# Eight more weight tiles of the distance layer made ahead, in the first layer

**Profiler page.** One profiled execution on the slowest core, in us unless ns is written; L12 is line 12 of the kernel. 1 busy time (PEld: TensorE's weight loads), 2 busy tenths in 40 slices (PEclk: granted clock), 3 DMA queues, 4 the chain that ended last, 5 costly groups with the idle time before them and its releaser, 6 DMA issues.

```text
span 2707.0 us, 24600 instructions
## 1 busy us (share of the span) xinstructions
PE 2421.1 (89%) x7889; PEld 1147.5 (42%) x7889; DVE 1974.2 (73%) x3474; ACT 969.7 (36%) x1053; POOL 302.0 (11%) x398
## 2 busy tenths in 40 slices
PE   6999899989998999589999995678786999899994
PEld 4444344444444444344444443533334444333442
DVE  3766576657675776769999997757866662899987
ACT  3454545454545444520000004789992010000000
POOL 2000000000000000000000000000000004675240
PEclk8999999999999999789999997789888999999997
DMA  7989898979897999414344323166635888554521
GB/s 276 355 313 355 300 349 328 354 278 350 313 354 277 348 338 351 174 67 157 150 155 152 134 87 125 45 245 246 262 134 233 326 325 327 141 146 134 136 70 31
DMA packets 143185, 625.45 MB, mean 231 GB/s; under 512 B 13840, under 2 KB 43184, under 8 KB 89440
## 3 DMA queue, kind: packets, MB, share of 16 engines
q1 hardware_dynamic: 119392, 539.06, 54.2%
q0 software_dynamic: 19072, 51.38, 6.1%
q10 hardware_dynamic: 4608, 33.56, 2.9%
HBM read 522.95 MB, written 75.83 MB: 221 GB/s over the span
## 4 chain that ended last, share of the span: by engine, by line
PE 68%; DVE 13%; ACT 8%; issue 6%; DMA 3%; POOL 2%; SPq 0%; ACTq 0%; DVEq 0%; POOLq 0%
PE PS L715 32%; PE PS L821 16%; PE PS L910 8%; PE PS L888 5%; DVE OT L1771 4%; PE PS L690 2%; PE PS L700 2%; DVE R L1648 2%; DVE R L1655 2%; DVE st L1380 2%; ACT R L1182 2%; POOL V L635 1%; ACT R L1204 1%; ACT X L1071 1%; DMA VS<-R 1%
## 5 line engine op out<-in xcount | busy, mean ns | idle before, releaser
L715 PE MATMUL PS<-A,VS 128*128 128x512 f32 x2048 | 990.0, 606 | 39.0 <-DMA VS<-R 19.1
L715 PEld LDWEIGHTS PS<-A,VS 128*128 128x128 f32 x2048 | 373.7, 193 | 384.3 <-issue 361.1
L821 PE MATMUL PS<-R 128*128 128x512 f32 x1024 | 441.1, 592 | 0.0
L888 PE MATMUL PS<-A,R 128*128 128x512 fp8e4 x1536 | 340.6, 382 | 22.6 <-DVE OT L1771 21.1
L1317 DVE TENSOR_SCALAR R<-R 128x512 bf16<-128x512 bf16 x256 | 74.2, 290 | 370.8 <-ACT R L951 370.8
L951 ACT ACTIVATE R<-PS,cols 128x512 bf16<-128x512 f32 x256 | 173.6, 678 | 470.7 <-PE PS L690 470.7
L1540 DVE SCALAR_TENSOR_TENSOR R<-R,VS 128x1024 f32<-128x1024 f32 x256 | 322.7, 1280 | 17.9 <-PE PS L821 17.5
L1771 DVE TENSOR_TENSOR OT<-OT,PS 128x2048 f32<-128x2048 f32 x126 | 287.9, 2285 | 33.8 <-PE PS L888 31.2
L821 PEld LDWEIGHTS PS<-R 128*128 128x128 f32 x1024 | 193.9, 190 | 240.6 <-issue 238.4
L888 PEld LDWEIGHTS PS<-A,R 128*128 128x128 bf16 x1536 | 145.6, 98 | 217.6 <-DVE OT L1771 49.8
L1335 DVE MAX8 R<-PS 128x8 bf16<-128x128 f32 x1024 | 223.1, 281 | 0.0
(11 more groups left out here) (237 smaller groups left out, 2478.4 us busy)
## 6 DMA issues: line engine op xcount, KB each, us to landing
A<-in_adjT SPq DMA_DIRECT2D x208, 2048.0 KB, 9.5
onehot_d<-R POOLq DMA_DIRECT2D x128, 256.0 KB, 7.2
A<-s_d SPq DMA_DIRECT2D x16, 2048.0 KB, 7.6
A<-onehot_d SPq DMA_DIRECT2D x32, 1024.0 KB, 7.1
VS<-V SPq DMA_DIRECT2D x128, 128.0 KB, 7.8
s_d<-R ACTq DMA_DIRECT2D x16, 1024.0 KB, 9.3
s_d<-OT ACTq DMA_DIRECT2D x16, 1024.0 KB, 9.1
VS<-R SPq DMA_DIRECT2D x64, 128.0 KB, 10.5
```

The lines of the kernel that those rows point to most:

```text
L715: ins = pe.matmul(bank(k), VS[:, b, jj, :], A[b][:, jj * HALF + k * BANK:jj * HALF + (k + 1) * BANK], start=it == 0 and b == 0 and jj == 0 ...
L821: last = pe.matmul(agg_bank(q, k, e), Y[:, k, s, :], QA[:, n % 4, e * BANK:(e + 1) * BANK], start=s == 0, stop=s == NT - 1)
L888: last = pe.matmul(bank(4 * (g % 2) + i), OP[:, e, j, :], hot[:, k, j % HOTS, i * BANK:(i + 1) * BANK], start=e == 0, stop=e == 2)
```

**Starting point.**

| what | value |
|---|---|
| median time | 2705.34 us |
| the profiled execution: its own time / its span | 2708.88 us / 2707.0 us |
| TensorE (PE) busy | 2421.1 us (89%) |
| VectorE (DVE) busy | 1974.2 us (73%) |
| ScalarE (ACT) busy | 969.7 us (36%) |
| mean granted TensorE clock, share of full speed | 0.947 |
| HBM traffic | 221 GB/s over the span |
| load of a block of adj into A: issue to landing, median | 9.5 us, 2048 KB |
| store of a weight tile from OT: the same | 9.1 us, 1024 KB |
| first layer | from about 30 us to 1080 us |
| distance layer, products to last activation | 1743 to 2036 us |

**Task.**

```python
def _L2_gnn_ref(z, dist_matrix, W, B, mu, sigma):
    h = z @ W + B
    mask = (dist_matrix < 0.5) & ~jnp.eye(N, dtype=bool)
    r = jnp.where(mask, dist_matrix, 1.0)
    sens = jnp.exp(-(1.0 / r - 1.0 / mu[0]) ** 2 / (2.0 * sigma[0] ** 2))
    S = jnp.where(mask, sens, 0.0)
    return S @ h

x = _layernorm(x + adj @ (f2 * (adj @ (relu(adj @ (f1 * (adj @ (x @ W1)))) @ W2))))  # L0
x = _layernorm(x + attention(x, adj > 0, ...))                                       # L1
x = _layernorm(x + _L2_gnn_ref(x, adj, L2_W, L2_B, mu, sigma))                       # L2
x = _layernorm(x + graph_pool(relu(adj @ (x @ L3_W) + L3_b), adj))                   # L3
```

**Change tried.** For 8 units of the first layer (u = 0, 3, 4, 7, 9, 13, 18, 22, the list `also`) a second weight tile is made, in the memory of X, and stored in a fifth part of `s_d`. A round of the distance layer then has four tiles by A[0] and A[1], one that is loaded ready into U, and three live ones. TensorE's order in a round is tiles 0 to 3, the ready one, the live ones, and it waits for all four VS pieces first. The load of X moves from behind pass 0 to behind pass 2, after a wait for the extra stores. The sync engine's load loop of the first layer is unrolled.

```diff
--- before.py
+++ after.py
@@ -59,7 +59,7 @@
         smax_d = nc.dram_tensor("smax_d", (4 * NT, P), F32, kind="Internal").ap()
         order_d = nc.dram_tensor("order_d", (N, REST), U32, kind="Internal").ap()
         best_d = nc.dram_tensor("best_d", (N, P), F32, kind="Internal").ap()
-        s_d = nc.dram_tensor("s_d", (4 * 2 * ITERS * P, HALF), F32, kind="Internal").ap()
+        s_d = nc.dram_tensor("s_d", (5 * 2 * ITERS * P, HALF), F32, kind="Internal").ap()
         table_d = nc.dram_tensor("table_d", (N + P, P), F32, kind="Internal").ap()
 
 
...
+        wr = X[:, 0:NT // 2, :].rearrange("p t c -> p (t c)")
+        wu = X[:, NT // 2:NT, :].rearrange("p t c -> p (t c)")
+
+        def made_too(n):
+            return 4 + n % ITERS % 3
+
+        def live(n):
+            return [k for k in range(4, 8) if k != made_too(n)]
+
+        also = [u for u in range(6 * ITERS) if made_too(u) == 4 + u // (2 * ITERS)]
+
+        def live_count(n, b=3):
+            return 3 * n + sum(k // 2 <= b for k in live(n))
+
         sr = region(15232, HALF)
         ZB = region(15232 + HALF, HALF, BF16).rearrange("p (w n) -> p w n", w=2)
         xT_s = OT
@@ -357,6 +381,8 @@
                     sp.wait_ge(a_out[b], u0)
                     if units and b % 2 == 0:
                         sp.wait_ge(mk[b // 2], u0)
+                    if units and b == 2:
+                        sp.wait_ge(w_cut, sum(u < u0 for u in also))
                     if units and b == 0:
                         sp.wait_ge(s_cut, u0)
 ...
+                if units:
+                    for n in range(1, 2 * ITERS):
+                        for b in range(NBUF):
+                            j = blk(n // ITERS, n % ITERS, b ^ swap)
+                            sp.wait_ge(a_out[b], n + u0)
+                            if b % 2 == 0:
+                                sp.wait_ge(mk[b // 2], n + u0)
+                            if b == 0:
+                                sp.wait_ge(s_cut, n + u0)
+                            if b == 2 and any(u < n + u0 for u in also):
+                                sp.wait_ge(w_cut, sum(u < n + u0 for u in also))
+                            load_A(b, j, n // ITERS)
+                            load_V(b, j, v)
+                    return
                 with sp.Fori(1, 2 * ITERS) as n:
                     h = sp.snap(n // ITERS)
                     first = sp.snap((n * 8 + h * 16) % NT, max_val=NT - 8)
                     for b in range(NBUF):
                         j = sp.snap(first + 2 * (b ^ swap), max_val=NT - 2)
                         sp.wait_ge(a_out[b], n + u0)
-                        if units and b % 2 == 0:
-                            sp.wait_ge(mk[b // 2], n + u0)
-                        if units and b == 0:
-                            sp.wait_ge(s_cut, n + u0)
                         load_A(b, j, h)
                         load_V(b, j, v)
 
             for p in range(4):
                 product_loads(USES_L0 + 2 * ITERS * p, v_of(p), swapped(p), 2 * p + 2, True)
-                if p == 0:
+                if p == 2:
+                    sp.wait_ge(w_out, 16 * len(also))
                     sp.dma_start(X[:, :, :], x.rearrange("(t p) c -> p t c", p=P)).then_inc(x_in, 16)
 
...
+            s_rows = s_d.rearrange("(k n p) c -> p k n c", k=5, n=2 * ITERS)
 
             def load_live(b, n):
 
-                j = (16 * (n // ITERS) + 8 * n + 2 * b) % NT
-                load_A(b, j, n // ITERS)
+                ks = [k for k in live(n) if k // 2 == b]
+                h, first, m = n // ITERS, (16 * (n // ITERS) + 8 * n) % NT, len(ks)
+                at = ks[0] % 2 * HALF
+                sp.dma_start(A[b][:, at:at + m * HALF].rearrange("p (k n) -> p k n", k=m),
+                             adjT[(first + ks[0]) * P:(first + ks[0] + m) * P, h * HALF:(h + 1) * HALF]
+                             .rearrange("(k p) n -> p k n", p=P)).then_inc(a_in[b], 16)
+
+            def load_more(n):
+
+                r = (4 * 2 * ITERS + n) * P
+                sp.dma_start(U[:, 4 * (n % 2) + made_too(n) - 4, :], s_d[r:r + P, :]).then_inc(u_in[n % 2], 16)
 
             def load_made(b, n):
 
@@ -470,11 +516,14 @@
             load_live(2, 0)
             for w in range(2):
                 sp.wait_ge(s_out[w], 8 * USES_L2)
+            sp.wait_ge(w_out, 16 * len(also))
             for b in range(2):
                 load_made(b, 0)
...
             sp.wait_ge(x_ready, 2)
+            for n in range(2):
+                load_more(n)
...
-                    sp.wait_ge(t_made, 4 * (n - 1) + 2 * (b - 1))
+                    sp.wait_ge(t_made, live_count(n - 1, b))
                     load_live(b, n)
                 for b in range(2, 4):
                     sp.wait_ge(a_out[b], n + USES_L2)
                     load_V(b, j + 2 * b, V[:, :, :])
+                if n < 2 * ITERS - 1:
+                    load_more(n + 1)
 
 
...
                     pe.wait_ge(vs_in[b], 16 * (USES_L2 + n + 1))
-                    for m in range(8):
-                        jj, k = m // 4, m % 4
+                order = [0, 1, 2, 3, made_too(n)] + live(n)
+                for i, j in enumerate(order):
+                    b, jj = j // 2, j % 2
+                    if i == 4:
+                        pe.wait_ge(u_in[n % 2], 16 * (n // 2 + 1))
+                    if i > 4:
+                        pe.wait_ge(e_made, 3 * n + i - 4)
+                    for k in range(4):
                         at = slice(jj * HALF + k * BANK, jj * HALF + (k + 1) * BANK)
-                        live = 2 * (b - 2) + jj
-                        if b >= 2 and k == 0:
-                            pe.wait_ge(e_made, 4 * n + live + 1)
-                        rhs = A[b][:, at] if b < 2 else U[:, 4 * (n % 2) + live, k * BANK:(k + 1) * BANK]
+                        rhs = A[b][:, at] if b < 2 else U[:, 4 * (n % 2) + j - 4, k * BANK:(k + 1) * BANK]
                         ins = pe.matmul(bank(4 * h + k), VS[:, b, jj, :], rhs,
-                                        start=n % ITERS == 0 and b == 0 and jj == 0,
-                                        stop=n % ITERS == ITERS - 1 and b == NBUF - 1 and jj == 1)
-                    ins.then_inc(a_out[b], 1)
+                                        start=n % ITERS == 0 and i == 0,
+                                        stop=n % ITERS == ITERS - 1 and i == 7)
+                    if all(m // 2 != b for m in order[i + 1:]):
+                        ins.then_inc(a_out[b], 1)
...
+            def w_step(u, step):
+
+                e = also.index(u)
+                if step == 0:
+                    act.wait_ge(w_cut, e + 1)
+                    if e > 0:
+                        act.wait_ge(w_out, 16 * e)
+                    act.activation(wu, wr, ACT.Ln, bias=cols[:, 13:14]).then_inc(w_ln, 1)
+                elif step == 1:
+                    act.wait_ge(w_ln, e + 1)
+                    act.activation(wu, wu, ACT.Exp, scale=-1.0).then_inc(w_guess, 1)
+                elif step == 2:
+                    act.wait_ge(w_newton, e + 1)
+                    act.activation(wu, wu, ACT.Square, scale=cols[:, 11:12], bias=cols[:, 12:13]).then_inc(w_square, 1)
+                elif step == 3:
+                    act.wait_ge(w_square, e + 1)
+                    act.activation(wu, wu, ACT.Exp, scale=-1.0).then_inc(w_exp, 1)
+                else:
+                    act.wait_ge(w_exp, e + 1)
+                    r = (4 * 2 * ITERS + u % (2 * ITERS)) * P
+                    act.dma_start(s_d[r:r + P, :], wu).then_inc(w_out, 16)
+
...
+                        if c < 3 and u - 1 in also:
+                            w_step(u - 1, 2 + c)
+                        if c in (3, 4) and u in also:
+                            w_step(u, c - 3)
...
             def guess(k, n, step):
 
-                b, jj, i = 2 + k // 2, k % 2, 4 * n + k
-                u = U[:, 4 * (n % 2) + k, :]
+                j = live(n)[k]
+                b, jj, i = j // 2, j % 2, 3 * n + k
+                u = U[:, 4 * (n % 2) + j - 4, :]
                 if step == 0:
                     act.wait_ge(s_made, i + 1)
                     if n > 1:
@@ -1184,7 +1266,7 @@
                     act.wait_ge(lnr, i + 1)
                     act.activation(u, u, ACT.Exp, scale=-1.0).then_inc(u_made, 1)
 
...
             for n in range(2 * ITERS):
-                for k in range(4):
+                for k in range(3):
                     guess(k, n, 1)
-                for k in range(4):
+                for k in range(3):
                     for step in range(2):
                         weight(k, n, step)
                 if n < 2 * ITERS - 1:
-                    for k in range(4):
+                    for k in range(3):
                         guess(k, n + 1, 0)
...
+            def w_kept(u):
+
+                h, it, p, e = u // ITERS % 2, u % ITERS, u // (2 * ITERS), also.index(u)
```

(69 more changed lines are left out.)

**Effect.** The edit saved 0.69% of the run time.

The changed kernel takes 2687.35 us (median of 6 runs, 2685.07 to 2692.75) against 2706.73 us before (6 runs). The ratio is 0.9931, 95% interval 0.9919 to 0.9943: about 19 us faster.

| stretch | before | after | difference |
|---|---|---|---|
| store of the last unit's tile issued, first layer | 1103.53 us | 1108.30 us | +4.8 us |
| attention products begin | 1185.00 us | 1194.97 us | +5.2 us more |
| distance products begin | 1743.42 us | 1752.88 us | -0.5 us |
| distance products end | 2034.35 us | 2014.74 us | -29.1 us |
| end of the span | 2707.0 us | 2687.0 us | -0.4 us |

What follows compares the result with a forecast made beforehand. The prediction took the VectorE and ScalarE chain to bound the distance round, TensorE close behind, and TensorE to be busy for most of the first layer. Sum: 2705 - 36 + 21 = 2690 us, range 2665 to 2720.

Steps and rivals of the forecast that it cites:

- Gain and cost: Gain of 36 us from shorter distance rounds and one cut less ahead of them; cost of 21 us in the first layer.
- 6.4 us off a round of 36.14 us: Distance layer: one live tile less saves 2 x 2.28 us in VectorE and about 1.9 us in ScalarE, leaving 29.7 us.
- the time of a round in the changed kernel: Distance layer: 31.5 us a round, the chain's 29.7 us plus a few us; 7.5 rounds x 4.6 us = 34 us gained.
- the wait for all four VS pieces: Distance layer: TensorE waits at each round's start, the last piece being loaded only after the round before; a few us.
- The first layer was priced at 21 us: First layer: 12 us of TensorE stalls in eight units and about 9 us once in unit 23.
- the stall of 1.5 us in each of the eight units: First layer: extra VectorE and ScalarE passes stall TensorE, as two corrections stand in VectorE's last two chunks; 12 us in all.
- The late load of X: First layer, unit 23: sync queue waits for the last extra store, then loads 2 MB of X before VectorE's block; about 9 us.
- One cut less ahead of the distance layer: Ahead of the distance layer: one cut less gains 2.3 us.
- The slower end: Serial VS wait costs 4 us a round more and the eight units lose 3 us each: about 2730 us; slower 0.23 overall.
- the 3 us of stall in each of the eight units: First layer: the slower end's price for the eight units with an extra tile, 3 us lost in each.

**Why the prediction was right, and which terms were off.**

Measured is 2687 us against a forecast of 2690 us, with the direction right. Gain and cost were both put too high, by about 7 us and 9 us, and that the sum came within 3 us is owed to these errors cancelling.

- The main cause of the outcome: in the distance layer the chain through VectorE and ScalarE carries three live tiles a round instead of four. The layer's products went from 290.9 to 261.9 us, a gain of 29 us, while a kernel that makes and stores the extra tiles but doesn't read them kept its 290.5 us. The prediction took 6.4 us off a round of 36.14 us, which leaves 29.7 us for this chain alone. With the changed kernel's waits out of the way (each VS piece waited for at its first use, the live blocks asked for ahead of the two made buffers) the chain took 29.65 us. This step was right.
- The step that was mis-sized is the time of a round in the changed kernel: 31.5 us predicted, 33.3 us measured, so 34 us of gain were forecast for the rounds and 29 us came. The prediction named the wait for all four VS pieces, which is there (20.9 us in eight rounds). It missed that the live blocks are asked for behind the second made buffer in the sync queue, half a round into TensorE's work, so that VectorE waits 58.6 us for them instead of 15.9 us. With the live loads put first in the queue the kernel took 2669.67 us, with VS waited for at its first use 2673.99 us, with both 2653.66 us.
- The first layer was priced at 21 us. With that half of the change alone the kernel was 12 us slower (8 to 16 us), 5.9 us of them in the first layer of its profiled execution; the rest is in no profile. The step that failed here is the stall of 1.5 us in each of the eight units, 12 us in all: in the changed kernel the products of unit 22, which makes an extra tile, took their usual 31.43 us, and only around two such units in a row were 2.4 us lost. VectorE came to the first chunk of the next unit 2.3 us late, at 812.80 us, but TensorE's first product that needs that chunk stands a third into the unit, at 815.99 us; idle times of 3.67 and 2.90 us follow in VectorE, in which it catches up. The late load of X was priced at 9 us and showed as 5.6 us: the last extra store let X go 4.3 us after its issue and not 9.1 us, VectorE waited 4.45 us for the block behind X, and TensorE 2.60 us for VectorE.
- One cut less ahead of the distance layer was priced at 2.3 us. The stretch of VectorE there is 2.7 us shorter, but only 0.5 us is left of it from the start of the attention to the distance layer: slower small products ahead of it took 1.3 us, the first wait for VS, now for all four pieces, is 1.9 us longer (4.88 us against 2.96 us), and 1.0 us came off in between.
- One stretch was in no term: the start of the attention took 5.2 us more, at a clock of 0.63 instead of 0.82. It does not come with the extra tiles every time: in the one profile of the kernel with the first-layer half alone the clock was 0.79. The nine other executions of that kernel had a lower mean clock and no profile, so that they may have lost time there. What sets it is open.
- The slower end that the prediction named (2730 us) did not come, as its two prices were each too high: the uncovered VS wait is 2.2 to 2.6 us a round, and of the 3 us of stall in each of the eight units about nothing shows.

By the runs the change gave about 31 us in the distance layer and around it and cost 12 us elsewhere: the difference between the ratios 0.9931 (the whole change) and 1.0045 (its first-layer half alone) is 0.0114 of 2705 us, which is 31 us, give or take 5 us by the two intervals.

**What to carry to other kernels.**

When work is taken off the chain that sets a stage, write down what each load waits for in its issuing queue, in order: one wait that was hidden behind the old chain can hold all that stand behind it. Here more than half of the benefit was left in the order of two loops and the place of one wait, and moving these took the kernel from 2687.35 to 2653.66 us, 34 us beyond the change's 19 us. An engine that is two thirds busy can take more passes at little cost where some time is left before anyone reads its next result, and idle time follows in which it catches up. Waits of TensorE can cost more than their own length, as the products behind them may run at a lower clock; whether that is worth anything depends on whether TensorE sets the stage.

**What the hardware showed that was not expected.**

- The granted clock in the distance layer was higher the less TensorE waited: 0.91 with 55 us of waits before, 0.96 with 32 us in the changed kernel, 1.00 with 10 us with both edits. The same 512 records of products were busy for 238.4, 234.3 and 223.1 us.
- A short gap had its price in every second round. With the live loads first, TensorE stood for 2.14 to 2.18 us ahead of each round but the first; in turn the first 32 records of a round then took 15.67 us and 13.97 us. In a round of the first kind TensorE was granted 0.57 of its clock in the first 4 us (1874.34 to 1878.34 us), in one of the second kind 1.00 (1905.88 to 1909.88 us). No run here tells why they take turns.
- Kernels with almost the same program came through the same 26 us idle stretch ahead of the attention differently: the 64 records of small products after it took 10.6 us in the kernel before, with the first-layer half alone and with VS waited for at its first use, and 13.65 us in the changed kernel and in the two with the live loads first, where the clock stayed at 1.2 GHz longer. No run here tells why.
